# Expert gate logits of a Mamba and two-expert block: sums on VectorE in place of two-column products on TensorE

## The chip, the cores and the metric

One core of one Trainium2 chip. The metric is the device time of one execution in microseconds; the kernel before is given by the median of three runs, and by one profiled execution whose trace is read here. PE is TensorE, DVE VectorE, ACT ScalarE, POOL GpSimd and SP SyncE, whose queue issues most of the loads and stores.

## The reference

The input is x, 16 sequences of 256 tokens of 256 numbers, all in float32. Two residual blocks follow each other:

```
x = x + layernorm(mamba(layernorm(x)))
x = x + layernorm(experts(layernorm(x)))

experts(x):                       # H = 256
    scores = softmax(x @ Wg.T)    # Wg is [2, H]: two logits a token
    first = argmax(scores) == 0
    out0 = gelu(x @ W0a.T + b0a) @ W0b.T + b0b      # hidden size 512
    out1 = relu(x @ W1a.T + b1a) @ W1b.T + b1b
    return out0 where first, out1 elsewhere
```

Both experts are computed for all tokens, and the gate then chooses. The change concerns the two logits, x @ Wg.T; the softmax does not change which one is larger and is left out by both kernels.

## The kernel before

The program is one call of `mamba_block` and one of `expert_block`, each with one instruction stream per engine, written out by hand with semaphores: a wait in a stream holds everything behind it on that engine, and nothing is reordered. A block ends when all its streams have ended. Tokens are worked on in eight passes (`PAIRS`) of two sequences, 512 tokens, which lie as four blocks (`NBC`) of 128 tokens on the partitions, or, transposed, as two tiles (`KT`) of 128 features on the partitions with 512 tokens in a row.

The mamba block takes the first 1640 us. Of it only the loads at its start matter here: SP issues the four quarters of the projection weights (`load_quarter`, line 343; the last one only after `s_wsplit` says that the first stage buffer is free, line 361), and ACT rounds each to `w_hi` (line 821) and DVE takes the rest to `w_lo` (line 939). Near its end, in `experts_norm` (line 1202), DVE normalizes the first pass's tokens in place in `x_in`, and these are transposed and split to `xh_hi` and `xh_lo` for the expert block's first pass.

The expert block computes each matrix product in three parts, high by high, high by low and low by high (`split3`, line 1354), from operands that are split in two. In a pass its engines do this, in the order in which each stream has it:

- PE: eight up tiles (`up`, line 1379), 128 hidden features of one expert by 512 tokens, six products each, into two buffers in turn; tile m waits for ACT's reading of tile m - 2 (`f_act`). Behind up tiles 1 to 4 stands `gate_logits` (line 1369) for one token block each: six products with 128 tokens as weights and two columns of the gate, into `p_gt`. Then the first expert's down products (`down`, line 1391; 48 products in two halves), the transposes of the next pass's normalized tokens, feature tile 0 (`transposes`, line 1360; waits for all of `x_norm`), the first half of the second expert's down products (24), the transposes of feature tile 1, and the second half (24).
- ACT: for each hidden tile the activation into `hid` (line 1443; two buffers in turn, so tile m waits for `h_lo` of tile m - 2) and its rounding to `h_hi` (line 1448); at the end of the pass the rounding of the transposed tokens to `xh_hi` (line 1429); then `second_expert` (line 1431), which scales the second expert's output by the gate.
- DVE (`one_pass`, line 1587): `h_lo` of each tile m (line 1556), and behind it, at fixed tiles, the rest: `combine` of the pass before at m = 0 and 1 (line 1564), its output statistics and variance at m = 2 (lines 1571 to 1579), the input statistics of the next pass at m = 3 (line 1523), `norm_out` of the pass before at m = 4 (line 1584), the next pass's variance `f_ve` at m = 5 (line 1531), and the gate comparison at m = 6 (`gate`, line 1545: a copy of the eight logits a token row from PSUM, `first_wins`, `second_wins`). Then `x_norm` of the next pass (line 1538, four operations), and `xh_lo` (line 1543) when PE and ACT have made its parts.
- POOL: adds the chosen biases to the second expert's output (`add_bias`, line 1480), takes the power -1/2 for the two normalizations (lines 1468 and 1491), adds the residual to the output (line 1494) when `norm_out` is done, and, when the gate is known, scales the two bias rows by it (`choose_bias`, line 1470; eight products and a sum).
- SP: loads `x_in` of the next pass when its reader is done (line 1342), stores the output of the pass before, loads the residual `x_res`. Ahead of the passes it loads the biases, the identity and the gate weights `raw_gt` (lines 1330 to 1333), four numbers on each partition, which DVE splits in `split_gate` (line 1514).

The first pass and the last are written out by themselves, and the six between are a loop (`run`, line 1321).

Of the kernel before, what the change touches and what calls it, by code (L numbers as in the profile page):

```python
# [149 lines left out]
def mamba_block(nc, w_hi, w_lo, u_in, xh_hi, xh_lo, w_up, w_down, u, w_tiles, w_za, z_bias, conv_w, conv_b, d_skip, rms_w, w_out, mats, pick, marks, cs_dram, x1_dram):  # L150

    with ExitStack() as ctx:
# [6 lines left out]
        def sem(name):  # L160
            return ctx.enter_context(nc.semaphore(name))
# [75 lines left out]
        s_first = sem("s_first")  # L237
        s_eln, s_epow = sem("s_eln"), sem("s_epow")
# [102 lines left out]
        def _(sp_):  # L341
# [18 lines left out]
            load_quarter(2)  # L360
            sp_.wait_ge(s_wsplit, 1)
# [66 lines left out]
            sp_.wait_ge(s_x1out, 16 * (PAIRS + 1))  # L428

# [818 lines left out]
def expert_block(nc, w_hi, w_lo, x_in, xh_hi, xh_lo, x1_dram, b_up, b_down, w_gate, mats, out):  # L1248

    with ExitStack() as ctx:  # L1250
# [14 lines left out]
        gt_hi, gt_lo = sb("gt_hi", [P, KT * E], F32R), sb("gt_lo", [P, KT * E], F32R)  # L1265
        raw_gt = sb("raw_gt", [P, KT * E])
# [18 lines left out]
        p_x, p_gt = ps("p_x"), ps("p_gt")  # L1285

        f_small, f_bu, f_wgt = sem("f_small"), sem("f_bu"), sem("f_wgt")
# [4 lines left out]
        f_gl, f_gate = sem("f_gl"), sem("f_gate")  # L1292
# [34 lines left out]
        @block.sync  # L1327
        def _(sp_):
            sp_.sem_inc(f_x, 16)
            sp_.dma_start(bu[:], b_up).then_inc(f_bu, 16)  # L1330
            sp_.dma_start(ident[:], mats[:, 0:P]).then_inc(f_small, 16)
            sp_.dma_start(raw_gt[:], w_gate).then_inc(f_small, 16)  # L1332
            sp_.dma_start(flat(bd), b_down.rearrange("(o n) -> o n", o=1).broadcast_to([P, E * DM])).then_inc(f_small, 16)
            sp_.sem_inc(f_out, 16)

            def store(i):
                sp_.wait_ge(f_sum, i + 1)
                sp_.dma_start(of_pass(out_p, i), y0[:]).then_inc(f_out, 16)

            def one_pass(i):  # L1340
                if not is_last(i):
                    sp_.wait_ge(f_ln, i * 13 + 13)
                    sp_.dma_start(x_in[:], of_pass(x1_p, i + 1)).then_inc(f_x, 16)
                if not is_first(i):
                    store(i - 1)
                sp_.dma_start(x_res[:], of_pass(x1_p, i)).then_inc(f_res, 16)

            run(sp_, one_pass)
            store(PAIRS - 1)
            sp_.wait_ge(f_out, 16 * (PAIRS + 1))  # L1350

        @block.tensor
        def _(pe):
# [72 lines left out]
        def _(act):  # L1426
# [4 lines left out]
            def second_expert(i):  # L1431

                act.wait_ge(f_gate, i * 3 + 3)
# [31 lines left out]
        def _(pool):  # L1465
# [4 lines left out]
            def choose_bias(i):  # L1470

                pool.wait_ge(f_gate, i * 3 + 3)
# [40 lines left out]
        def _(dve):  # L1513
            def split_gate():
                dve.wait_ge(f_small, 16 * 3)
                nc.vector.tensor_copy(gt_hi[:], raw_gt[:]).then_inc(f_wgt, 1)
                dve.wait_ge(f_wgt, 1)
                nc.vector.tensor_tensor(gt_lo[:], raw_gt[:], gt_hi[:].bitcast(F32), ALU.subtract).then_inc(f_wgt, 1)
# [26 lines left out]
            def gate(i):  # L1545

                dve.wait_ge(f_gl, i + 1)
                nc.vector.tensor_copy(flat(logits), p_gt[:, 0:NBC * E]).then_inc(f_gate, 1)
                dve.wait_ge(f_gate, i * 3 + 1)
                nc.vector.tensor_tensor(first_wins[:], logits[:, :, 0], logits[:, :, 1], ALU.is_ge).then_inc(f_gate, 1)  # L1550
                dve.wait_ge(f_gate, i * 3 + 2)
# [35 lines left out]
            def one_pass(i):  # L1587
                for m in range(HT):
                    hidden_lo(i, m)
                    if not is_first(i):  # L1590
# [21 lines left out]
            split_gate()  # L1612
# [8 lines left out]
def program(nc, t, cs_dram, x1_dram, out):  # L1621
    with ExitStack() as ctx:

        w_hi = ctx.enter_context(nc.sbuf_tensor("w_hi", [P, KT, TILES * P], F32R))
# [6 lines left out]
                    cs_dram, x1_dram)  # L1631
        expert_block(nc, w_hi, w_lo, x_in, xh_hi, xh_lo, x1_dram, t["b_up"], t["b_down"], t["w_gate"], t["mats"], out)
# [42 lines left out]
```

## Time and profile before

| | |
|---|---|
| median of three runs | 1878.93 us (1878.62 to 1897.59) |
| the profiled execution's own time | 1879.92 us |
| its span, first to last instruction | 1878.1 us |
| mean granted clock of PE, as a share of 2.4 GHz | 0.798 |
| busy in the whole span: PE, DVE, ACT, POOL | 95%, 58%, 42%, 21% |
| gate products on PE | 192 of 128x2 columns, from 1657.2 to 1847.0 us |

Times in rows are microseconds from the span's start, unless they are marked ns. A row of a timeline has the start, the duration, the engine, the line in the code, the operation, the output tile and the inputs, the shapes, how many it joins (x4), and in brackets the idle time of the engine ahead of it and what ended it. An instruction's duration contains its latency, so the next one on the engine can start before it is over: the step from one start to the next is what a row of like instructions costs. A stall behind another engine's hold on memory is not shown as idle but as a longer duration.

### The profile page before, as it was taken

How to read it: one execution, taken by the hardware profiler on the slowest of the kernel's cores; microseconds unless marked ns; L12 is line 12 of the kernel's file. 1: busy time of each engine (PE TensorE's matmuls, PEld its weight loads, DVE VectorE, ACT ScalarE, POOL GpSimd, SP SyncE). 2: the span in 40 equal slices, each digit the busy share in tenths (PEclk: the TensorE clock that was granted, in tenths of full speed). 3: DMA queues.
4: the chain of work that ended last, by engine and by line, in shares of the span. 5: the costliest groups of instructions: out<-in, count | busy, mean ns of one | idle time of the engine just before them, and what ended most of it. 6: DMA issues, size and time to landing. Idle time of an engine off the chain costs nothing. (4 is left out here: it accounts for less than half of the span.)

```text
span 1878.1 us, 28695 instructions
## 1 busy us (share of the span) xinstructions
PE 1785.3 (95%) x10152; PEld 1498.7 (80%) x10152; DVE 1080.1 (58%) x2025; ACT 793.6 (42%) x1134; POOL 403.0 (21%) x467
## 2 busy tenths in 40 slices
PE   3899999999999999999999999999999999689996
PEld 3688888888888888888888887888878888579996
DVE  7656656564656556655665565556565552346774
ACT  3444454344434444345434542444345333144453
POOL 0111022111210122012201211121102111237666
PEclk9877778787878787878787877878777775589998
DMA  5000000000000000000000000000000002012211
GB/s 162 6 1 13 5 2 19 18 2 6 13 16 9 6 13 12 13 6 13 13 13 6 3 23 13 6 1 25 13 5 2 13 13 68 0 53 67 67 52 38
DMA packets 32595, 38.82 MB, mean 21 GB/s; under 512 B 2394, under 2 KB 31066, under 8 KB 31740
## 3 DMA queue, kind: packets, MB, share of 16 engines
q1 hardware_dynamic: 32240, 35.93, 5.9%
q8 instruction: 88, 1.44, 0.3%
q0 software_dynamic: 224, 1.09, 0.3%
q14 instruction: 43, 0.35, 0.1%
HBM read 28.93 MB, written 9.18 MB: 20 GB/s over the span
## 5 line engine op out<-in xcount | busy, mean ns | idle before, releaser
L1064 DVE SCALAR_TENSOR_TENSOR bc<-p_proj,cw,bc 128x510 f32<-128x510 f32 (+2 forms) x768 | 567.9, 741 | 445.8 <-ACT bc L704 441.2
L857 POOL TENSOR_SCALAR_AFFINE_SELECT decay<-decay 128x512 f32<-128x512 f32 x256 | 164.3, 642 | 1341.0 <-ACT decay L750 1341.0
L704 ACT ACTIVATE bc<-p_proj,cb,cw 128x512 f32<-128x512 f32 x256 | 198.8, 776 | 550.3 <-PE p_proj L436 550.2
L524 PEld LDWEIGHTS p_g<-bc 64*128 64x128 f32 x2048 | 318.4, 235 | 101.5 <-issue 101.3
L524 PE MATMUL p_g<-bc 64*128 64x128 f32 x2048 | 373.6, 335 | 0.0
L537 PEld LDWEIGHTS p_y<-x_tok,mixed 128*128 128x128 f32 x2048 | 299.1, 225 | 28.0 <-issue 10.4
L537 PE MATMUL p_y<-x_tok,mixed 128*128 128x8 f32 x2048 | 320.6, 284 | 0.0
L436 PE MATMUL p_proj<-xh_hi,w_hi 128*128 128x512 f32 x544 | 290.1, 533 | 31.0 <-DVE bc L1064 15.4
L750 ACT ACTIVATE decay<-p_d 128x512 f32<-128x512 f32 x256 | 152.6, 596 | 291.8 <-PE p_d L510 285.1
L436 PE MATMUL p_proj<-xh_hi,w_lo 128*128 128x512 f32 x544 | 264.8, 487 | 0.0
L436 PE MATMUL p_proj<-xh_lo,w_hi 128*128 128x512 f32 x544 | 263.1, 484 | 0.0
L1072 DVE TENSOR_TENSOR mixed<-p_g,decay 128x512 f32<-128x512 f32 x256 | 175.5, 686 | 85.8 <-PE p_g L524 68.6
L436 PEld LDWEIGHTS p_proj<-xh_hi,w_hi 128*128 128x128 f32 x544 | 129.0, 237 | 55.9 <-DVE bc L1064 20.9
L436 PEld LDWEIGHTS p_proj<-xh_hi,w_lo 128*128 128x128 f32 x544 | 132.0, 243 | 34.5
L436 PEld LDWEIGHTS p_proj<-xh_lo,w_hi 128*128 128x128 f32 x544 | 131.4, 241 | 16.4
L713 ACT ACTIVATE bc<-bc 128x1024 f32<-128x1024 f32 x128 | 127.8, 1047 | 0.4
L510 PE MATMUL p_d<-d_mov,d_stat 58*128 58x128 bf16 x1024 | 117.6, 245 | 5.9 <-ACT decay L750 3.6
L580 PEld LDWEIGHTS p_y<-states,bc 128*128 128x128 f32 x512 | 83.7, 233 | 19.8 <-issue 9.4
L580 PE MATMUL p_y<-states,bc 128*128 128x16 f32 x512 | 96.6, 304 | 0.0
L566 PEld LDWEIGHTS p_t<-x_dec,b_tok 128*128 128x128 f32 x512 | 84.5, 228 | 12.6 <-issue 2.9
L510 PEld LDWEIGHTS p_d<-d_mov,d_stat 58*128 58x128 bf16 x1024 | 69.4, 105 | 28.0 <-issue 17.5
L566 PE MATMUL p_t<-x_dec,b_tok 128*128 128x16 f32 x512 | 89.2, 290 | 0.0
(145 smaller groups left out, 2086.3 us busy)
## 6 DMA issues: line engine op xcount, KB each, us to landing
x_in<-u SPq DMA_DIRECT2D x9, 512.0 KB, 3.5
bc<-w_tiles SPq DMA_DIRECT2D x4, 1088.0 KB, 11.1
z_raw<-u SPq DMA_DIRECT2D x8, 512.0 KB, 3.6
x_dram<-u_norm SPq DMA_DIRECT2D x8, 512.0 KB, 2.9
x_in<-x_dram SPq DMA_DIRECT2D x8, 512.0 KB, 3.9
x_res<-x_dram SPq DMA_DIRECT2D x8, 512.0 KB, 4.4
out<-y SPq DMA_DIRECT2D x8, 512.0 KB, 3.0
bc<-w_up SPq DMA_DIRECT2D x1, 1024.0 KB, 5.5
```

The costliest lines, as they stand in the source:

```text
L436: r = nc.tensor.matmul(out, x, y, start=(k == 0 and m == 0), stop=(last and m == 2))
L510: r = nc.tensor.matmul(p_d[:, c * P:(c + 1) * P], d_stat[:, q, c * P:(c + 1) * P], d_mov[:, q % 2, k, c * P:(c + 1) * P], start=True, stop ...
L524: r = nc.tensor.matmul(p_g[g % 2][:, c * P:(c + 1) * P], bc[rows, tb, c * P:(c + 1) * P], bc[rows, tb + 1, c * P:(c + 1) * P], start=True, ...
L537: r = nc.tensor.matmul(p_y[:, c * 64 + k * HDIM:c * 64 + (k + 1) * HDIM], mixed[:, g % NM, c * P:(c + 1) * P], x_tok[:, c, g * HDIM:(g + 1 ...
L566: r = nc.tensor.matmul(t[:, at:at + 2 * HDIM], b_tok[:, j // 2, a * P:(a + 1) * P], x_dec[:, b, (q * QH + 2 * j) * HDIM:(q * QH + 2 * j + ...
L580: r = nc.tensor.matmul(p_y[:, at:at + 2 * HDIM], bc[:, tc_, (2 * b + 1) * P:(2 * b + 2) * P], states[:, j, b, :], start=True, stop=True)
L704: nc.scalar.activation(dst, p_proj[m % 2][:], ACT.Identity, bias=cb[:, m:m + 1], scale=cw[:, m, TAPS - 1:TAPS]).then_inc(s_tap3, 1)
L713: nc.scalar.activation(v, v, ACT.Silu).then_inc(s_silu, 1)
L750: nc.scalar.activation(decay[:, g % NL], p_d[:], ACT.Exp).then_inc(s_exp, 1)
L857: pool.affine_select(out=v, in_=v, compare_op=ALU.is_ge, fill=0.0, base=0, pattern=[[0, NBC], [1, P]], channel_multiplier=-1).then_inc(s_m ...
L1064: nc.vector.scalar_tensor_tensor(out=d3[:, :, shift:], in0=src[:, :, :SEQ - shift], scalar=cw[:, m, w:w + 1], in1=d3[:, :, shift:], op0=AL ...
L1072: nc.vector.tensor_tensor(mixed[:, g % NM], p_g[g % 2][:], decay[:, g % NL], ALU.mult).then_inc(s_m, 1)
```

## The change

The logits are summed on DVE from the normalized tokens themselves, in which each token has its own partition. For each token block and expert one SCALAR_TENSOR_TENSOR multiplies the 256 numbers of a token with the gate row of the expert, which lies on all partitions (`gate_w`), and writes the sum along the row out as the logit; the products go to `gate_x`, which nobody reads. In the first pass the eight sums stand ahead of the pass and read `x_in`; in the others two of them stand behind the work of each of the tiles 0 to 3 and read `x_norm`. PE's gate products, their PSUM bank, the split of the gate weights and the copy of the logits go. The gate weights come in the layout of the products, so the mamba block's SP stream first writes them to DRAM as two plain rows (`gate_rows`), and the expert block's SP stream loads these to all partitions. SP's load of `x_in` for the second pass waits for the first pass's sums, and PE's wait for the small loads moves from the second up tile to the first transposes.

```diff
 # mamba_block, block.sync
             load_quarter(2)
+            for e in range(EXPERTS):
+                sp_.dma_start(gate_rows[e], w_gate.rearrange("p (k e) -> e k p", e=EXPERTS)[e],
+                              allow_slow_non_contiguous=True).then_inc(s_gate, 16)
             sp_.wait_ge(s_wsplit, 1)
             load_quarter(3)
...
             sp_.wait_ge(s_x1out, 16 * (PAIRS + 1))
+            sp_.wait_ge(s_gate, 32)
 # expert_block
-        gt_hi, gt_lo = sb("gt_hi", [P, KT * E], F32R), sb("gt_lo", [P, KT * E], F32R)
-        raw_gt = sb("raw_gt", [P, KT * E])
+        gate_w = sb("gate_w", [P, E, DM])
+        gate_x = sb("gate_x", [P, NBC, E, DM])
 # block.sync
-            sp_.dma_start(raw_gt[:], w_gate).then_inc(f_small, 16)
+            sp_.dma_start(flat(gate_w), gate_rows.rearrange("(o e) k n -> o (e k n)", o=1).broadcast_to([P, E * DM])).then_inc(f_small, 16)
...
                 if not is_last(i):
+                    if is_first(i):
+                        sp_.wait_ge(f_logit, NBC * E)
                     sp_.wait_ge(f_ln, i * 13 + 13)
                     sp_.dma_start(x_in[:], of_pass(x1_p, i + 1)).then_inc(f_x, 16)
 # block.tensor
-            def gate_logits(i, c):
-                if not is_first(i) and c == 0:
-                    pe.wait_ge(f_gate, i * 3)
-                cols = slice(c * P, (c + 1) * P)
-                for k in range(KT):
-                    r = split3(p_gt[:, c * E:(c + 1) * E], xh_hi[:, k, cols], xh_lo[:, k, cols],
-                               gt_hi[:, k * E:(k + 1) * E], gt_lo[:, k * E:(k + 1) * E], k == 0, k == KT - 1)
-                if c == NBC - 1:
-                    r.then_inc(f_gl, 1)
...
                     up(i, m)
-                    if is_first(i) and m == 1:
-                        pe.wait_ge(f_small, 16 * 3)
-                        pe.wait_ge(f_wgt, 2)
-                    if 1 <= m <= NBC:
-                        gate_logits(i, m - 1)
                 down(i, 0, 0)
                 down(i, 0, 1)
+                if is_first(i):
+                    pe.wait_ge(f_small, 16 * 3)
                 if not is_last(i):
                     transposes(i + 1, 0)
 # block.vector
-            def split_gate():
...
+            def gate_logits(i, c):
+
+                source = x_in if is_first(i) else x_norm
+                for e in range(E):
+                    nc.vector.scalar_tensor_tensor(out=gate_x[:, c, e], in0=source[:, c], scalar=1.0, in1=gate_w[:, e],
+                                                   op0=ALU.mult, op1=ALU.mult,
+                                                   accum_out=logits[:, c, e:e + 1]).then_inc(f_logit, 1)
...
             def gate(i):
 
-                dve.wait_ge(f_gl, i + 1)
-                nc.vector.tensor_copy(flat(logits), p_gt[:, 0:NBC * E]).then_inc(f_gate, 1)
-                dve.wait_ge(f_gate, i * 3 + 1)
+                dve.wait_ge(f_logit, i * NBC * E + NBC * E)
                 nc.vector.tensor_tensor(first_wins[:], logits[:, :, 0], logits[:, :, 1], ALU.is_ge).then_inc(f_gate, 1)
...
                         if m == 4:
                             norm_out(i - 1)
+                    if m < NBC and not is_first(i):
+                        gate_logits(i, m)
                     if m == 6:
                         gate(i)
...
-            split_gate()
+            dve.wait_ge(f_small, 16 * 3)
+            for c in range(NBC):
+                gate_logits(0, c)
             run(dve, one_pass)
```

## Rows read from the trace of the kernel before

**Rows 1.** Windows view, a middle expert pass; from PEclk: granted clock, DMA share, GB/s.
```profile
1759.10:1785.30 26.20, 26.20 (x179) 24.08 (x178) 17.38 (x43) 13.22 (x22) 17.85 (x15) 1.00 0.19 60
```

**Rows 2.** Timeline of PE: first products of up tiles 4, 5, 6, 7.
```profile
1740.38 0.48 PE L1357 MATMUL p_up<-xh_hi,w_hi 128*128 128x512 f32 x1
...
1742.43 0.48 PE L1357 MATMUL p_up<-xh_hi,w_hi 128*128 128x512 f32 x1
...
1743.90 0.39 PE L1357 MATMUL p_up<-xh_hi,w_hi 128*128 128x512 f32 x1
...
1745.26 0.39 PE L1357 MATMUL p_up<-xh_hi,w_hi 128*128 128x512 f32 x1
```

**Rows 3.** Timeline of DVE over one middle expert pass (start us, us).
```profile
1762.24 1.10 DVE L1556 TENSOR_TENSOR h_lo<-hid,h_hi 128x512 fp32r<-128x512 f32 x1 [4.46 <-ACT h_hi L1448]
1763.27 0.86 DVE L1564 SCALAR_TENSOR_TENSOR y<-p_dn,first_wins,y 128x256 f32<-128x256 f32 x2
...
1770.67 1.38 DVE L1584 TENSOR_SCALAR y<-y,f_mv,f_rstd 128x256 f32<-128x256 f32 x4
...
1772.97 1.98 DVE L1531 TENSOR_SCALAR f_ve<-f_mv 128x4 f32<-128x4 f32 x1
...
1775.47 0.15 DVE L1548 COPY logits<-p_gt 128x8 f32<-128x8 f32 x1
1775.66 0.16 DVE L1550 TENSOR_TENSOR first_wins<-logits 128x4 f32<-128x4 f32 x1
...
1775.95 0.69 DVE L1556 TENSOR_TENSOR h_lo<-hid,h_hi 128x512 fp32r<-128x512 f32 x1
1776.56 1.96 DVE L1538 TENSOR_SCALAR x_norm<-x_in,f_mv,f_rstd 128x256 f32<-128x256 f32 x4
...
1788.40 1.13 DVE L1556 TENSOR_TENSOR h_lo<-hid,h_hi 128x512 fp32r<-128x512 f32 x1 [4.46 <-ACT h_hi L1448]
```

**Rows 4.** Timeline of PE around the transposes of the same pass.
```profile
1778.32 0.28 PE L1357 MATMUL p_dn<-w_lo,h_hi 128*128 128x256 f32 x1
1778.44 0.28 PE L1357 MATMUL p_dn<-w_hi,h_lo 128*128 128x256 f32 x1
1778.65 0.65 PE L1366 MATMUL p_x<-f_ident,x_norm 128*128 128x128 f32 x4
```

**Rows 5.** Timeline of POOL in the same pass.
```profile
1772.21 2.70 POOL L1494 TENSOR_TENSOR y<-y,x_res 128x1024 f32<-128x1024 f32 x1 [2.47 <-DVE y L1584]
1775.03 1.39 POOL L1468 TENSOR_TENSOR f_rstd<-f_ve,f_mhalf 128x4 f32<-128x4 f32 x1
```

**Rows 6.** View of line 1021: duration in ns, min/median/max.
```profile
L1021 DVE SCALAR_TENSOR_TENSOR sp<-a_log,a_abs x8: 280/370/384, 47.4 to 1387.9; 128x128 f32<-128x128 f32 x8
```

**Rows 7.** Timeline of ACT: a square and its accumulator read.
```profile
1623.93 0.40 ACT L781 ACTIVATE y_sum<-u_norm 128x256 f32<-128x256 f32 x1
1624.23 0.19 ACT L781 ACTIVATION_READ_ACCUMULATOR y_sum<-u_norm 128x1 f32 x1
```

**Rows 8.** Timeline of DVE and PE in the first expert pass.
```profile
1656.72 0.17 DVE L1516 CAST gt_hi<-raw_gt 128x4 fp32r<-128x4 f32 x1 [9.40 <-DMA bd<-b_down]
...
1657.01 0.69 DVE L1556 TENSOR_TENSOR h_lo<-hid,h_hi 128x512 fp32r<-128x512 f32 x1
...
1668.29 0.29 PE L1357 MATMUL p_dn<-w_hi,h_hi 128*128 128x256 f32 x1
```

**Rows 9.** Timeline of ACT in the prologue: the last weight quarter.
```profile
25.43 2.02 ACT L821 ACTIVATE w_hi<-bc 128x2176 fp32r<-128x2176 f32 x1 [0.69 <-DMA bc<-w_tiles]
```

**Rows 10.** Timeline of DVE in the last pass, and the chain that ended last.
```profile
1848.09 0.69 DVE L1556 TENSOR_TENSOR h_lo<-hid,h_hi 128x512 fp32r<-128x512 f32 x1 [0.77 <-ACT h_hi L1448]
...
1854.35 1.18 POOL bias L1475
```

**Rows 11.** Windows view: PE idle behind the transposes, and PE's return.
```profile
1642.00:1644.00 2.00, 0.00 (x0) 0.00 (x0) 0.88 (x4) 0.00 (x0) 1.01 (x1) 0.68 0.00 0
1650.70:1657.00 6.30, 5.49 (x12) 3.80 (x12) 0.24 (x2) 3.20 (x5) 0.00 (x0) 0.55 0.52 147
```

More of the change, by code:

```diff
@@ L147, in expert_weights, with mamba_block @@
     return {"up": (view(w_hi, 0, 0, up), view(w_lo, 0, 0, up)), "dn": (view(w_hi, 0, n, dn), view(w_lo, 0, n, dn))}
-def mamba_block(nc, w_hi, w_lo, u_in, xh_hi, xh_lo, w_up, w_down, u, w_tiles, w_za, z_bias, conv_w, conv_b, d_skip, rms_w, w_out, mats, pick, marks, cs_dram, x1_dram):
+def mamba_block(nc, w_hi, w_lo, u_in, xh_hi, xh_lo, w_up, w_down, u, w_tiles, w_za, z_bias, conv_w, conv_b, d_skip, rms_w, w_out, mats, pick, marks, cs_dram, x1_dram, w_gate, gate_rows):
     with ExitStack() as ctx:
@@ L237, in mamba_block @@
         s_first = sem("s_first")
+        s_gate = sem("s_gate")
         s_eln, s_epow = sem("s_eln"), sem("s_epow")
@@ L1245, in _, with expert_block @@
             take_experts_norm()
-def expert_block(nc, w_hi, w_lo, x_in, xh_hi, xh_lo, x1_dram, b_up, b_down, w_gate, mats, out):
+def expert_block(nc, w_hi, w_lo, x_in, xh_hi, xh_lo, x1_dram, b_up, b_down, gate_rows, mats, out):
     with ExitStack() as ctx:
@@ L1284, in expert_block @@
         p_dn = [[ps(f"p_dn{h}{e}") for e in range(E)] for h in range(2)]
-        p_x, p_gt = ps("p_x"), ps("p_gt")
-        f_small, f_bu, f_wgt = sem("f_small"), sem("f_bu"), sem("f_wgt")
+        p_x = ps("p_x")
+        f_small, f_bu = sem("f_small"), sem("f_bu")
         f_x, f_res, f_out = sem("f_x"), sem("f_res"), sem("f_out")
@@ L1291, in expert_block @@
         f_xhi, f_xlo = sem("f_xhi"), sem("f_xlo")
-        f_gl, f_gate = sem("f_gl"), sem("f_gate")
+        f_logit, f_gate = sem("f_logit"), sem("f_gate")
         f_up, f_act = sem("f_up"), sem("f_act")
@@ L1431, in second_expert @@
             def second_expert(i):
-                act.wait_ge(f_gate, i * 3 + 3)
+                act.wait_ge(f_gate, i * 2 + 2)
                 for c in range(NBC):
@@ L1470, in choose_bias @@
             def choose_bias(i):
-                pool.wait_ge(f_gate, i * 3 + 3)
+                pool.wait_ge(f_gate, i * 2 + 2)
                 pool.sem_inc(f_held, 1)
@@ L1513, in _ @@
         def _(dve):
-            def split_gate():
[L1515 to L1518, printed above, removed]
+            def gate_logits(i, c):
[4 more added lines that the diff above has]
+                                                   accum_out=logits[:, c, e:e + 1]).then_inc(f_logit, 1)
             def norm_stats(i):
@@ L1545, in gate @@
             def gate(i):
-                dve.wait_ge(f_gl, i + 1)
-                nc.vector.tensor_copy(flat(logits), p_gt[:, 0:NBC * E]).then_inc(f_gate, 1)
-                dve.wait_ge(f_gate, i * 3 + 1)
+                dve.wait_ge(f_logit, i * NBC * E + NBC * E)
                 nc.vector.tensor_tensor(first_wins[:], logits[:, :, 0], logits[:, :, 1], ALU.is_ge).then_inc(f_gate, 1)
-                dve.wait_ge(f_gate, i * 3 + 2)
+                dve.wait_ge(f_gate, i * 2 + 1)
                 nc.vector.tensor_scalar(second_wins[:], first_wins[:], -1.0, 1.0, ALU.mult, ALU.add).then_inc(f_gate, 1)
@@ L1622, in program @@
     with ExitStack() as ctx:
+        gate_rows = nc.dram_tensor("gate_rows", (EXPERTS, KT, P), F32, kind="Internal").ap()
         w_hi = ctx.enter_context(nc.sbuf_tensor("w_hi", [P, KT, TILES * P], F32R))
@@ L1630, in program @@
                     t["conv_w"], t["conv_b"], t["d_skip"], t["rms_w"], t["w_out"], t["mats"], t["pick"], t["marks"],
-                    cs_dram, x1_dram)
-        expert_block(nc, w_hi, w_lo, x_in, xh_hi, xh_lo, x1_dram, t["b_up"], t["b_down"], t["w_gate"], t["mats"], out)
+                    cs_dram, x1_dram, t["w_gate"], gate_rows)
+        expert_block(nc, w_hi, w_lo, x_in, xh_hi, xh_lo, x1_dram, t["b_up"], t["b_down"], gate_rows, t["mats"], out)
 def kernel(L0_attn_u, L0_attn_W_in, L0_attn_z_bias, L0_attn_conv_w, L0_attn_conv_b, L0_attn_D, L0_attn_rms_w,
```

## The prediction

> **What bounds the kernel now.** I read the granted clock first, then the windows pass by pass over the expert stage, then the timelines of PE and DVE inside one pass, and last the tail.
>
> The change touches only the expert stage, about the last 230 us, and a little of the prologue. In a middle pass of that stage (there are six alike, and a first and a last) PE is busy for all 26.20 us, at the granted clock 1.00, that is 2.4 GHz, while DVE is busy for 17.38 [rows 1]. By shares alone PE is the bound and DVE has 8.8 us to spare. The timelines say otherwise. DVE's work of a pass is one unbroken run: the first `h_lo` starts at 1762.24, after 4.46 us of idle, and the last of four `x_norm` operations ends at 1776.56 + 1.96 = 1778.52, and between them no row shows a wait [rows 3]. PE's down products step by 0.12 us; the last before the transposes starts at 1778.44, and the transposes, which read `x_norm`, start at 1778.65, that is 0.21 later and 0.13 after `x_norm` ends [rows 4]. So two loops close at the same point within 0.1 us: PE's own work, and a loop of DVE's run (16.3 us) and what follows from `x_norm` back to the next first `h_lo` (transposes, the second expert's down products, up tile 0, its two ACT operations), 1788.40 - 1778.52 = 9.9 us. The period 1788.40 - 1762.24 = 26.16 [rows 3] is both. Whatever lengthens DVE's run lengthens the pass, and whatever shortens PE alone gains nothing.
>
> **What the change removes.** An up tile with gate products behind it takes 1742.43 - 1740.38 = 2.05 us, one without 1745.26 - 1743.90 = 1.36 [rows 2]: 0.69 a group, four groups in a pass, 2.75 us, in eight passes 22.0. In the middle passes PE only comes to the transposes 2.75 us earlier and waits there. On DVE the copy of the logits out of PSUM goes, 1775.66 - 1775.47 = 0.19 a pass [rows 3]. The gate comparison then waits for DVE's own sums, long done at tile 6.
>
> **What it adds to DVE.** Eight sums a pass, each a SCALAR_TENSOR_TENSOR of 128x256 with two inputs in SBUF and an accumulator written out, two behind each of the tiles 0 to 3, inside the run. None is in the trace, so the step d of one is bounded. An `h_lo` (128x512, both inputs in SBUF) steps by 1776.56 - 1775.95 = 0.61 [rows 3]. The same instruction on 128 columns takes 0.28 at least [rows 6], against `h_lo`'s 0.69: 0.41 for 384 columns, 1.07 ns each, so 256 columns fewer are 0.27 less and a sum steps by 0.34. That is the low end, with a free accumulator. What an accumulator costs is seen on ACT alone: an accumulator read of 0.19 follows each square, and starts 0.30 after it [rows 7]; the 0.19 overlaps what comes next by about 0.09, so it adds 0.10. I take d = 0.34 + 0.10 = 0.44. High end: the combine operations, the same instruction at this size, take 0.86 for two, 0.43 [rows 3], and a small DVE operation 0.17 [rows 8] that hides nowhere: 0.60. I take 0.44 because the sum is nearest to `h_lo` in operands.
>
> Middle passes: 8 x 0.44 - 0.19 = 3.33 each, six of them 20.0 (bounds 2.53 to 4.61, so 15.2 to 27.7). Is there slack in the run that could swallow this? The one long stall is `f_ve`, 1.98 [rows 3], which waits for POOL's addition of the residual, 1772.21 + 2.70 = 1774.91 [rows 5]; but that addition starts when `norm_out` ends (1770.67 + 1.38), so both move together and the stall stays. The sums stand ahead of it. ACT's waits for `h_lo` (the `hid` buffer two tiles back) make PE's up tiles wait in turn; that costs nothing, as PE has 23.4 us of work left in a pass of 29.5 and its 48 down products ahead of the transposes (5.8 us at the step of 0.12) still end before the later `x_norm`.
>
> A rule of the Trainium skill bears on the sums against POOL: "SBUF — State Buffer", § Who interferes with whom, says that a DVE instruction with two SBUF inputs contends with a GpSimd instruction that reads SBUF, the later one standing still for the whole of the other. POOL's power operation (1.39 us) would be met by the sums of tiles 2 or 3 once a pass, and by the rule the sum would be up to 6 x 1.4 = 8 us more, about 1909. The row agrees for the long additions (`f_ve`), but for the power operation it doesn't: `h_lo` at 1775.95 takes its plain 0.69 beside the one from 1775.03 to 1776.42 [rows 3, 5]. I add nothing.
>
> **First pass.** Its eight sums stand ahead of the pass, behind the wait for the small loads, which ends at 1656.72 [rows 8]. The gate rows are now 256 KB to all partitions instead of 2 KB, but the next `x_in` and `x_res` loads, which shared the queue with them, now stand behind SP's new wait for these sums; I take the same landing. Queued behind the sums is all of DVE's first pass: the first `h_lo` moves from 1657.01 [rows 8] to 1656.72 + 3.52 = 1660.24. Up tile 4 waits for it through ACT, and tiles 4 to 7 then run at the pace 1.36 [rows 2]: 1660.24 + 0.61 + about 0.7 (half a pace, ACT) + 4 x 1.36 = 1667.0 against 1668.29, where the down products start now [rows 8]. That gains 1.3, of which I count half, 0.7, since a later landing takes it away; from +1.3 us gained to 2.8 lost (below, the clock). The load of `x_in` for pass 1 moves from SP's front to about 1660, and is needed 4 us later by statistics that have slack to `x_norm` of this pass; 0.
>
> **Last pass and tail.** Behind the last gate comparison stand POOL's eight bias products from 1854.35 on [rows 10], and they end the kernel. DVE's run of this pass has one wait that goes, 0.77 ahead of the fifth `h_lo` [rows 10]: 8 x 0.44 - 0.77 - 0.19 = 2.6 later (1.8 to 3.8).
>
> **Prologue.** Two loads of 256 single elements, DRAM to DRAM, are issued on SP between the third weight quarter and its wait for the first; queued behind are the fourth quarter and the next input load. ACT waits 0.69 for that quarter now [rows 9]. I count 0, up to 2 us if they hold the queue. The wait at the end of the block for them costs nothing after 1.6 ms.
>
> **Sum.** 20.0 + 2.6 - 0.7 = 21.9. The profiled execution took 1879.92, 1.0 above the median 1878.93, so I put it on the median: 1878.93 + 21.9 = 1900.8. Low: 15.2 + 1.8 - 1.3 = 15.7, 1894.6; high: 27.7 + 3.8 + 2.8 + 2 = 36.3, 1915.2.
>
> **Rivals.** (a) PE is the bound and DVE's sums fit its 8.8 us of idle: 22.0 less, 1857. For it stand the shares [rows 1]; it decides if the transposes do not wait for `x_norm`, so that the loop is PE's 23.4 us. Against it: the 0.13 behind `x_norm`'s end and the unbroken run. Chance 0.05. The row speaks against it: at half rate 128 columns would take 0.28 + 0.13 = 0.41, and all eight lie at 0.28 to 0.38 [rows 6]. Chance 0.10. The Trainium skill, "Vector Engine (DVE) Microarchitecture Reference", § 7, states this as a rule, with no port left for the accumulator, and those rows carry none. (d) PE's waits, 2.75 + 3.33 = 6.1 us a pass, let its clock fall. It fell from 1.00 in 1642 to 1644, with PE idle [rows 11], and stood at 0.55 when PE came back, where twelve up products took 5.5 us instead of 2.7: 2.8 lost. A fall ahead of up tile 7 is absorbed by the wait behind it; one at the transposes lies on the loop, whose PE work from there is 6.6 us. If half of that runs at 1.2 GHz, 3.3 a pass, 6 x 3.3 = 20 more, 1921. Chance 0.09.
>
> **How the numbers follow.** My forecast, d between 0.40 and 0.60 with the clock held, has 0.55. About 1%, 18.8 us, is what a measurement of this kernel can tell from no change; slower by more needs 1897.7. The forecast, (c) and (d) give 0.74 there, (b) 0.21 within, (a) 0.05 faster. The range, 1893 to 1916, takes in both bounds and leaves (a) and (d) out.
>
> **What would show it.** Right: a pass of about 29.5 us; DVE's run about 19.6 us; PE idle by about 6 us a pass in all, ahead of the last up tiles and of the transposes; the 64 sums stepping by 0.44; the first down product of pass 0 at or a little before 1668.3; POOL's last bias chain 2 to 3 us later against its pass. Wrong: a pass of 26 us or less with PE unbroken (a); sums of 0.7 (c); a granted clock under 1.00 in the passes together with slow down products (d); a `norm_out` or gate that starts earlier than the sums allow, which would mean slack that I did not see.

## The result, and the profile after

The changed kernel takes 1915.9 us, the median of ten runs, against 1879.6 for ten runs of the kernel before beside it: a ratio of 1.0199, with a 95% interval of 1.0153 to 1.0245. Slower was forecast, but by 21.9 us; it is about 36. The profiled execution took 1918.35 us with a span of 1916.6, that is 38.5 more than the span of before.

The first thing to read is where in the span these 38.5 us lie, since single runs of one kernel differ by up to 2% (1866 to 1899 for the kernel before), most of it in the mamba stage: in the traces of e3 to e12 (the experiments below), whose mamba stage has the code of before, that stage's last store comes between 1627 and 1672. Three marks divide the span: SP's load of `x_in` for the second mamba pass, SP's store of the last mamba pass (behind it is the expert stage), and the first `h_lo` of each expert pass on DVE.

| profiled execution | before | after | difference |
|---|---|---|---|
| load of `x_in` for the second mamba pass | 165.34 | 181.39 | +16.05 |
| from there to the last store of the mamba stage | 1481.78 | 1485.01 | +3.2 |
| that store to the first `h_lo` of the second expert pass | 36.64 | 34.66 | -2.0 |
| six middle expert passes | 156.82 | 176.72 | +19.9 |
| from there to the end | 37.52 | 38.82 | +1.3 |

**Prologue.** This is the timeline of SP, with the two new loads between the third and the fourth weight quarter, and below it that of ACT, which turns the quarters into `w_hi`:

```profile
13.29 1.43 SPq L346 DMA_DIRECT2D bc<-w_tiles  x1
14.77 6.44 SPq L363 DMA_DIRECT2D gate_rows<-w_gate  x2
21.25 0.96 SPq L346 DMA_DIRECT2D bc<-w_tiles  x1
```

```profile
23.86 2.02 ACT L826 ACTIVATE w_hi<-bc 128x2176 fp32r<-128x2176 f32 x1 [4.26 <-DMA bc<-w_tiles]
40.31 2.02 ACT L826 ACTIVATE w_hi<-bc 128x2176 fp32r<-128x2176 f32 x1 [14.42 <-DMA bc<-w_tiles]
```

SP needs 6.44 us to issue two loads of 1 KB each, and ACT then waits 14.42 us for the quarter that was issued behind them, where it waited 0.69 [rows 9]. The last `w_hi` starts 14.9 us later. The 16.05 at the next pass's load is a difference of single runs: the kernels without the loads (before, e3 to e12) issue it anywhere from 165.3 to 180.3, at granted clocks ahead of it (20 to 165 us) of 0.87 and 0.76. So only the 14.9 is read here as the loads' price. What PE's clock adds to it is not separated: PE did nothing from 30 to 45 us, and between 45 and 50, when its work came back, its granted clock was 0.50.

**Middle passes.** The windows view from first `h_lo` to first `h_lo`, to be read against [rows 1]:

```profile
1701.06:1730.89 29.83, 25.51 (x154) 22.54 (x153) 19.46 (x58) 13.21 (x23) 17.50 (x14) 0.94 0.19 53
1730.89:1760.73 29.84, 25.52 (x154) 22.57 (x153) 19.46 (x59) 13.22 (x23) 17.48 (x14) 0.94 0.18 53
1760.73:1789.02 28.29, 24.00 (x154) 21.00 (x153) 19.45 (x58) 13.19 (x23) 16.83 (x14) 1.00 0.19 56
1789.02:1819.34 30.32, 25.80 (x154) 22.55 (x153) 19.94 (x58) 13.24 (x23) 18.14 (x15) 0.94 0.18 52
1819.34:1847.64 28.30, 24.00 (x154) 21.05 (x153) 19.45 (x59) 13.23 (x23) 16.85 (x14) 1.00 0.19 56
1847.64:1877.78 30.14, 25.64 (x153) 22.41 (x152) 19.90 (x58) 13.22 (x23) 18.10 (x15) 0.94 0.12 35
```

There are two kinds of pass: two of 28.3 us at the granted clock 1.00, and four of 30 at 0.94. PE has waits in both now. The timeline of PE shows the longest of them, ahead of the transposes (where [rows 4] show none), and the chain of waits shows what follows it in a pass of either kind (start, duration):

```profile
1749.46 0.65 PE L1373 MATMUL p_x<-f_ident,x_norm 128*128 128x128 f32 x4 [2.23 <-DVE x_norm L1534]
...
1779.29 0.65 PE L1373 MATMUL p_x<-f_ident,x_norm 128*128 128x128 f32 x4 [2.19 <-DVE x_norm L1534]
...
1808.07 0.65 PE L1373 MATMUL p_x<-f_ident,x_norm 128*128 128x128 f32 x4 [2.21 <-DVE x_norm L1534]
...
1808.95 0.41 PE L1364 MATMUL p_dn<-w_hi,h_hi 128*128 128x256 f32 x1
```

```profile
1750.12 4.37 PE p_dn L1364 x24
...
1779.95 2.84 PE p_dn L1364 x24
```

Where the clock fell, behind a wait of 2.2 us, 12 to 16 of the 24 down products behind the transposes took 0.41 us instead of 0.28, and in the pass shown the 24 took 4.37 instead of 2.84: 1.5 us on the path.

On DVE the timeline of a pass with the clock at 1.00 answers [rows 3], and the view of the sums' line gives each one's duration (minimum, median and maximum in ns):

```profile
1760.73 0.69 DVE L1550 TENSOR_TENSOR h_lo<-hid,h_hi 128x512 fp32r<-128x512 f32 x1 [4.44 <-ACT h_hi L1442]
...
1762.12 0.42 DVE L1512 SCALAR_TENSOR_TENSOR gate_x<-x_norm,gate_w 128x256 f32<-128x256 f32 x1
1762.46 0.09 DVE L1512 DVE_READ_ACCUMULATOR gate_x<-x_norm,gate_w 128x1 f32 x1
1762.46 0.42 DVE L1512 SCALAR_TENSOR_TENSOR gate_x<-x_norm,gate_w 128x256 f32<-128x256 f32 x1
1762.81 0.09 DVE L1512 DVE_READ_ACCUMULATOR gate_x<-x_norm,gate_w 128x1 f32 x1
...
1773.73 1.97 DVE L1527 TENSOR_SCALAR f_ve<-f_mv 128x4 f32<-128x4 f32 x1
...
1777.30 1.86 DVE L1534 TENSOR_SCALAR x_norm<-x_in,f_mv,f_rstd 128x256 f32<-128x256 f32 x4
```

```profile
L1512 DVE SCALAR_TENSOR_TENSOR gate_x<-x_norm,gate_w x56: 407/418/428, 1702.5 to 1886.5; 128x256 f32<-128x256 f32 x56
L1512 DVE DVE_READ_ACCUMULATOR gate_x<-x_norm,gate_w x56: 75/82/94, 1702.8 to 1886.9; 128x1 f32 x56
```

A sum steps by 0.345 us (1762.12 to 1762.46, 1762.46 to 1762.81). The accumulator's read starts with the next instruction and costs no time of its own. `f_ve`'s stall of 1.97 stayed, as the prediction had it. From the first `h_lo` to the end of `x_norm` are 18.4 us here, 16.3 in [rows 3], and the pass is longer by the same 2.1. The last part of that run is POOL's as much as DVE's: the chain that ended last goes from `norm_out` over POOL's addition (2.67) and power (1.40) to `x_norm`, which starts 0.13 behind the power. The sums stand ahead of `norm_out`, so they lengthen both.

**Tail.** The last pass's first bias product on POOL starts at 1892.74, 14.96 us behind that pass's first `h_lo`; before it was 1854.35 [rows 10] and 13.77. It is 1.2 late.

### The profile page after: what moved, and what is told of

Read it like the earlier page. It is cut to its first block and busy times, and to the rows that moved or that the text cites. A ratio compares the mean times of both kernels' runs of the same rounds, so it can differ in the third digit from the quotient of the medians.

```text
span 1916.6 us, 28425 instructions
## 1 busy us (share of the span) xinstructions
PE 1781.5 (93%) x9960; PEld 1486.8 (78%) x9960; DVE 1098.9 (57%) x2143; ACT 793.7 (41%) x1134; POOL 401.1 (21%) x467
## 5 line engine op out<-in xcount | busy, mean ns | idle before, releaser
L542 PEld LDWEIGHTS p_y<-x_tok,mixed 128*128 128x128 f32 x2048 | 300.8, 226 | 28.2 <-issue 11.0
L441 PEld LDWEIGHTS p_proj<-xh_hi,w_hi 128*128 128x128 f32 x544 | 129.8, 239 | 69.5 <-DVE bc L1069 19.9
L585 PEld LDWEIGHTS p_y<-states,bc 128*128 128x128 f32 x512 | 84.1, 234 | 19.9 <-issue 9.6
```

The source lines that it names most:

```text
L441: r = nc.tensor.matmul(out, x, y, start=(k == 0 and m == 0), stop=(last and m == 2))
L542: r = nc.tensor.matmul(p_y[:, c * 64 + k * HDIM:c * 64 + (k + 1) * HDIM], mixed[:, g % NM, c * P:(c + 1) * P], x_tok[:, c, g * HDIM:(g + 1 ...
L585: r = nc.tensor.matmul(p_y[:, at:at + 2 * HDIM], bc[:, tc_, (2 * b + 1) * P:(2 * b + 2) * P], states[:, j, b, :], start=True, stop=True)
```

## The experiments

The theory behind the first four: the prologue pays about 16 us for the two loads, and the middle passes pay twice, for the sums and for a clock that PE's new waits let fall. All stage times are of profiled executions, as in the table above.

**e1: the kernel before with the two loads alone.**

```diff
             load_quarter(2)
+            for e in range(EXPERTS):
+                sp_.dma_start(gate_rows[e], w_gate.rearrange("p (k e) -> e k p", e=EXPERTS)[e], ...)
             sp_.wait_ge(s_wsplit, 1)
             load_quarter(3)
```

> The kernel before with the two DRAM-to-DRAM loads of the gate rows added to SP's prologue and nothing else; nobody reads what they write. Theory (the two loads hold the queue in front of the last weight quarter): ACT's w_hi of the last quarter starts at about 40 us instead of 25.43, with an idle time of about 14 ahead of it; the whole execution is about 16 us longer (ratio about 1.008); the expert stage stays at 231 us. Rival (the prediction's term, 0 to 2 us): w_hi at 25 to 27, ratio 1.000 to 1.001, and the 16 us in the changed kernel came from elsewhere.

Measured: ratio 1.0080 (1.0032 to 1.0127); expert stage 231.1 us. The timeline of ACT:

```profile
39.60 2.02 ACT L826 ACTIVATE w_hi<-bc 128x2176 fp32r<-128x2176 f32 x1 [13.40 <-DMA bc<-w_tiles]
```

The prologue's loss is the two loads' alone. The queue's packets show what they are (queue, packets, MB, share of the engines; the changed kernel has the same number of packets):

```profile
q1 hardware_dynamic: 32756, 35.93, 6.3%
```

The kernel before has 32240. The 516 more carry 512 numbers of 4 bytes: nearly every number travels as a packet of its own. The Trainium skill, "DMA: Bandwidth & Descriptors", § Rules for kernel authors, has this as a rule: a last dimension that is not contiguous becomes one descriptor per element and is to be rearranged. The trace agrees: 516 packets for 512 numbers.

**e2: the loads one place later.** They stand behind `load_quarter(3)` instead of ahead of its wait.

```diff
-            for e in range(EXPERTS):
-                sp_.dma_start(gate_rows[e], ...)
             sp_.wait_ge(s_wsplit, 1)
             load_quarter(3)
+            for e in range(EXPERTS):
+                sp_.dma_start(gate_rows[e], ...)
```

> The changed kernel with the two loads issued behind the last weight quarter instead of ahead of it. Theory (what is queued behind them pays): w_hi of the last quarter back at 25 to 27 us, the store of the last mamba pass at about 1650 instead of 1666, the expert stage still 250 us, in all about 16 us less than the changed kernel, 1899 (ratio to before about 1.010). Rival (the small packets disturb all that is in flight on the DMA engines, ahead of them too): w_hi at 35 to 40, no gain.

Measured: the store at 1646.98, expert stage 249.9, ratio 1.0150 (1.0085 to 1.0215). The timeline of ACT:

```profile
25.64 2.02 ACT L826 ACTIVATE w_hi<-bc 128x2176 fp32r<-128x2176 f32 x1 [0.57 <-DMA bc<-w_tiles]
```

The same loads cost the quarter nothing when it stands ahead of them. They hold up what is queued behind, not what is in flight: the input load that now follows them landed 16.3 us after its issue, against 7.8 in the kernel before, and no engine waited for it. The ratio misses the expected 1.010, and its interval overlaps those of the changed kernel and of e3, so the gain is read from the quarter and not from the whole times.

**e3: no staging.** The gate weights go to all partitions as they lie, and two DVE copies order them.

```diff
-            sp_.dma_start(flat(gate_w), gate_rows...broadcast_to([P, E * DM])).then_inc(f_small, 16)
+            sp_.dma_start(gate_raw[:], w_gate.rearrange("(o p) n -> o (p n)", o=1).broadcast_to([P, E * DM])).then_inc(f_small, 16)
...
+            for e in range(E):
+                nc.vector.tensor_copy(gate_w[:, e]..., gate_raw[:].rearrange("o (p k e) -> o e k p", ...)[:, e]).then_inc(f_wgt, 1)
```

> The changed kernel without the staging through DRAM: the gate weights go to all partitions as they lie (512 numbers a partition, whole), and two DVE copies ahead of the first sums put them in order. Theory: mamba stage as in the kernel before (w_hi at 25.4), the expert stage longer than the changed kernel's by the two copies at most, 250 to 251 us, total about 1899. Rival (the 16 us come from something else in the changed program): total 1910 or more.

Measured: the last `w_hi` at 26.06, expert stage 250.7 (middle passes 176.3), ratio 1.0117 (1.0057 to 1.0178). Together e1 and e3 give 1.0080 x 1.0117 = 1.0198, beside the change's 1.0199; that they agree so closely is luck, since each factor is known to half a per cent, and e2 in e3's place would give 1.0231. Its store came at 1659.1, in code equal to that of before there; such differences of the mamba stage are the scatter of single runs, and only the stages can be compared closely.

**e4: PE's gate products kept.** Four groups of them stand behind up tiles 1 to 4 again; nobody reads what they give.

```diff
                     up(i, m)
+                    if 1 <= m <= NBC:
+                        gate_products(i, m - 1)
```

> The kernel of e3 with PE's gate products of before kept beside the sums, their results unused. Theory (PE's idle time lets the clock fall in four of six middle passes and that lengthens them): granted clock 1.00 in all six, down products x24 after the transposes at 2.84 in each, middle passes 28.8 us each or 173 in all instead of 176.8 us, total about 4 us less than e3 in spite of 22 us more work on PE. Rival 1 (the clock follows something else): four passes still at 0.94, 176.8. Rival 2 (PE's work counts): passes of 30 us or more, 180 in all and upward.

Measured: middle passes 175.1 (28.3, 30.3, 29.8, 28.3, 30.2, 28.2), ratio 1.0117 (1.0027 to 1.0207). The theory missed: three passes still fell to 0.94. Rival 2 is out too: a pass that held the clock takes 28.3 with 26.2 us of PE work as with 24.0, so PE does not set the pass. The timeline of PE suggests why the clock fell: the products filled the waits ahead of the up tiles, but the one at the transposes is nearly as long as before (2.0 to 2.2).

```profile
1839.35 0.65 PE L1372 MATMUL p_x<-f_ident,x_norm 128*128 128x128 f32 x4 [2.19 <-DVE x_norm L1542]
```

(The first pass ran at the clock 0.79 here, and the expert stage is 257.6 mostly for that reason; e7 has the same.)

**e9: the wait at the transposes filled.** The theory after e4 is narrower: it is that wait.

```diff
                 if not is_last(i):
+                    for n in range(16):
+                        nc.tensor.matmul(p_idle[:, 0:DM], h_hi[:, 0, 0:P], dn_hi[:, 0], start=True, stop=True)
                     transposes(i + 1, 0)
```

> The kernel of e3 with 16 further products (128x256, into a bank that nobody reads) ahead of the transposes of each pass, to fill 1.9 of the 2.2 us that PE waits there. Theory (that wait lets the clock fall): granted clock 1.00 in all middle passes, each 28.3 us, 170 in all instead of 176.3; expert stage about 244. Rival 1 (the clock follows PE's idle time in all, 1.66 and 0.41 ahead of up tiles too): still 0.94 in three or four, 175 or more. Rival 2 (the products lengthen PE's path): 30 and more in every pass.

Measured: clock 1.00 in all six, middle passes 172.0 instead of 176.3, expert stage 248.5, ratio 1.0136 (1.0066 to 1.0207). Windows of the first two middle passes, and the timeline of PE at the transposes:

```profile
1685.70:1714.00 28.30, 25.87 (x169) 22.91 (x169) 19.43 (x59) 13.18 (x23) 16.89 (x14) 1.00 0.20 56
1714.00:1742.70 28.70, 26.09 (x169) 22.87 (x169) 19.88 (x58) 13.17 (x23) 17.40 (x15) 1.00 0.18 55
```

```profile
1759.39 2.05 PE L1406 MATMUL p_idle<-w_hi,h_hi 128*128 128x256 f32 x16
1761.76 0.65 PE L1368 MATMUL p_x<-f_ident,x_norm 128*128 128x128 f32 x4 [0.32 <-DVE x_norm L1531]
```

More work on PE makes the kernel's passes shorter, because 2.05 us of useless products stand where PE waited 2.2. The waits ahead of the up tiles (1.67 and 0.42) are still there, so rival 1 is out. The time expected was 170; the passes settle at 28.8, not 28.3, since from the second on the first `h_lo` meets POOL's last addition again and takes about 1.18 instead of 0.69, as it took 1.10 before [rows 3].

This splits the middle passes: 172.0 - 156.8 = 15.2 us for the sums, and 176.7 - 172.0 = 4.7 for the clock. The 4.7 is a net figure: the slow products alone are 4 x 1.5 = 6, and e9 loses some of that again at the first `h_lo`.

**e8: half the sums.** One sum a block over the difference of the gate rows, compared with zero.

```diff
-                for e in range(E):
-                    nc.vector.scalar_tensor_tensor(out=gate_x[:, c, e], ..., in1=gate_w[:, e], ...)
+                nc.vector.scalar_tensor_tensor(out=gate_x[:, c, 0], ..., in1=gate_w[:, 1], ...)
...
-                nc.vector.tensor_tensor(first_wins[:], logits[:, :, 0], logits[:, :, 1], ALU.is_ge)
+                nc.vector.tensor_scalar(first_wins[:], logits[:, :, 0], 0.0, None, ALU.is_ge)
```

> The kernel of e3 with one sum a token block instead of two, over the difference of the two gate rows (made once on DVE), and the comparison against zero: four sums a pass fewer, all still in DVE's run. Theory (a sum lengthens the pass by its step of 0.345, and PE's wait at the transposes, 1.4 us shorter, no longer lets the clock fall): passes of 26.9 to 27.4, clock 1.00 in all, middle passes 162 to 164 in all instead of 176.3, expert stage about 237. Rival (the passes are set by POOL's chain or by the clock): 28 or more a pass, 168 or more.

Measured: middle passes 163.7, clock 1.00 in all, expert stage 235.9, ratio 1.0114 (1.0030 to 1.0199; its traced mamba stage ended at 1664.5, against 1647.1 before, in equal code). Against e9, where the clock holds as well, 24 sums fewer are 172.0 - 163.7 = 8.3 us, 0.35 each: the step of a sum. One pass in the windows view:

```profile
1753.37:1780.77 27.40, 24.13 (x153) 21.03 (x153) 18.54 (x51) 13.22 (x23) 17.47 (x15) 1.00 0.20 57
```

**e5: all sums in DVE's longest gap**, behind the second `xh_lo`.

```diff
-                    if m < NBC and not is_first(i):
-                        gate_logits(i, m)
...
                     for k in range(KT):
                         norm_lo(i + 1, k)
+                    for c in range(NBC):
+                        gate_logits(i + 1, c)
```

> The kernel of e3 with all sums of a pass moved out of DVE's run into the idle time behind the second xh_lo (4.5 us there, 2.8 wanted). Theory (only what stands inside DVE's run counts): the run is 16.1 us again and a pass 26.0 where PE's clock holds; middle passes 156 us in all, or up to 162 if the wait at the transposes, which stays, lets the clock fall in four of six as in e3 (1.5 each); expert stage 230 to 236 us instead of 250.7. Rival (eight sums cost what they cost wherever they stand): middle passes 170 or more.

Measured: middle passes 169.0, all at the clock 1.00 and 28.2 us, expert stage 241.8, ratio 1.0010 (0.9951 to 1.0069). Neither the theory's number nor its rival's reason holds. The timelines of DVE and of POOL at the same time:

```profile
1741.10 0.41 DVE L1507 SCALAR_TENSOR_TENSOR gate_x<-x_norm,gate_w 128x256 f32<-128x256 f32 x1
...
1741.44 2.61 DVE L1507 SCALAR_TENSOR_TENSOR gate_x<-x_norm,gate_w 128x256 f32<-128x256 f32 x1
...
1743.99 1.52 DVE L1507 SCALAR_TENSOR_TENSOR gate_x<-x_norm,gate_w 128x256 f32<-128x256 f32 x1
...
1745.44 1.50 DVE L1507 SCALAR_TENSOR_TENSOR gate_x<-x_norm,gate_w 128x256 f32<-128x256 f32 x1
```

```profile
1741.14 2.63 POOL L1467 TENSOR_TENSOR bias<-bias 128x1024 f32<-128x1024 f32 x1
1743.94 2.72 POOL L1474 TENSOR_TENSOR y<-y,bias 128x512 f32<-128x512 f32 x2 [0.17 <-POOL bias L1467]
```

DVE was idle there because the first `h_lo` was not ready; POOL was adding. Three sums stand still through one addition each and take 5.63 us together instead of 1.25. Here the rule of "SBUF — State Buffer", § Who interferes with whom (the Trainium skill: the later of a two-input DVE instruction and a GpSimd instruction that reads SBUF stands still for the whole of the other), agrees with the trace for these additions.

**e10: four sums in each of the two earlier gaps**, behind `x_norm` and behind the first `xh_lo`, where POOL makes bias products.

```diff
                     for k in range(KT):
+                        dve.wait_ge(f_ln, i * 13 + 26)
+                        for c in (2 * k, 2 * k + 1):
+                            gate_logits(i + 1, c)
                         norm_lo(i + 1, k)
```

> The kernel of e3 with the sums of the next pass out of DVE's run, four behind x_norm and four behind the first xh_lo, that is, ahead of POOL's additions and in gaps of 1.45 and 2.59 us. Theory (e5 lost because three sums stood behind POOL's additions, 2.61, 1.52 and 1.50 instead of 0.42 each): all sums at 0.42, DVE's run 16.1 us, passes of 26.0 where PE's clock holds; PE waits about 2.6 us at the transposes, more than in e3, so the clock falls in three to five of six passes at 1.5 each: middle passes 160 to 164. Rival 1 (the clock holds): 156. Rival 2 (the sums lie on the way from x_norm to xh_lo): 168 or more.

Measured: middle passes 154.8 (25.9 each), clock 1.00 in all, expert stage 228.7 against 231.0, ratio 0.9989 (0.9943 to 1.0035). A middle pass in the windows view, DVE's timeline, and PE's at the transposes:

```profile
1719.20:1745.10 25.90, 23.66 (x154) 21.19 (x153) 20.34 (x59) 13.25 (x23) 19.00 (x15) 1.00 0.21 61
```

```profile
1733.34 1.87 DVE L1529 TENSOR_SCALAR x_norm<-x_in,f_mv,f_rstd 128x256 f32<-128x256 f32 x4
1735.24 0.57 DVE L1507 SCALAR_TENSOR_TENSOR gate_x<-x_norm,gate_w 128x256 f32<-128x256 f32 x1
...
1739.93 0.69 DVE L1534 TENSOR_TENSOR xh_lo<-p_x,xh_hi 128x512 fp32r<-128x512 f32 x1 [0.71 <-ACT xh_hi L1418]
```

```profile
1735.34 0.65 PE L1368 MATMUL p_x<-f_ident,x_norm 128*128 128x128 f32 x4 [1.53 <-DVE x_norm L1529]
```

The sums of these passes cost nothing now: they are out of DVE's run and ahead of POOL's additions, six of the eight at 0.41 to 0.42 and two at about 0.6. The second `xh_lo` still waits for ACT, so they delay nothing. The clock held in the six middle passes (the first pass ran at 0.93), against the theory and with rival 1: PE's wait at the transposes is 1.5 us here, not 2.6.

**e11: e10 with the filling products of e9.**

```diff
                 if not is_last(i):
+                    for n in range(16):
+                        nc.tensor.matmul(p_idle[:, 0:DM], h_hi[:, 0, 0:P], dn_hi[:, 0], start=True, stop=True)
                     transposes(i + 1, 0)
```

> The kernel of e10 with the 16 filling products of e9 ahead of the transposes. Theory (both costs of the change gone): granted clock 1.00 in all passes, 26.0 a pass, middle passes 156 in all, expert stage 227 to 229 us against 231 before; total 2 to 4 us under the kernel before (ratio 0.998 to 0.999), which the scatter of the whole times can't tell from no change. Rival (the clock falls all the same): 160 or more in the middle passes.

Measured: middle passes 159.3, expert stage 235.9, ratio 1.0032 (0.9994 to 1.0071). The middle passes are 4.5 us worse than e10's; the ratios overlap. The clock is 1.00, as it was without them, and PE no longer waits ahead of the transposes: 2.05 us of filling exceed the 1.5 that it waited, and the first `h_lo` moves so as to stand still behind POOL (1.66 us in DVE's timeline, 0.69 in e10's). Here the filling was longer than the wait, and the clock had no need of it.

**e6 and e7: the next pass's variance ahead of `norm_out`** on DVE, and its power on POOL ahead of the residual addition, in e5 and in the kernel before.

```diff
                         if m == 4:
+                            if not is_last(i):
+                                norm_variance(i + 1)
                             norm_out(i - 1)
...
                 pool.tensor_tensor(rstd2[:], ve2[:], mhalf[:], ALU.pow).then_inc(f_pow2, 1)
+                between()
```

(`between` is the next pass's `norm_pow`.)

> The kernel of e5 with the next pass's variance put ahead of norm_out, and its power on POOL ahead of the residual addition. Theory (DVE's run sets the pass, and the 1.9 us of f_ve behind POOL's addition go out of it): passes of 24.2 to 24.6 us, middle passes 145 to 148 in all, expert stage about 220, total about 10 us under the kernel before (ratio 0.994). Rival 1: POOL's chain (power, addition, eight bias products, two additions) sets the pass at about 26, total as e5. Rival 2: f_ve's stall goes to another DVE instruction, total as e5.

> The kernel before with the same two moves as e6 and its gate products on PE. Theory (two loops close at one point, so shortening DVE's alone gains nothing): passes 26.1, middle passes 156 to 157, ratio 1.00. Rival (DVE's run alone set the pass): 24.3 a pass, 146 in all, 11 us less.

Measured: e6 171.4 in the middle passes, ratio 1.0070 (1.0023 to 1.0116); e7 159.3, ratio 1.0029 (0.9968 to 1.0091). Both gain nothing and lose 2.4 in the middle passes (in e6 three of the six also ran at 0.94). In e7's timeline of DVE `f_ve` is quick, and the two `h_lo` behind it take 3.50 us instead of 1.28; in e6 it is the gate comparison, 2.37 instead of 0.15. That is e6's rival 2.

```profile
1741.11 0.17 DVE L1532 TENSOR_SCALAR f_ve<-f_mv 128x4 f32<-128x4 f32 x1
...
1742.49 3.50 DVE L1557 TENSOR_TENSOR h_lo<-hid,h_hi 128x512 fp32r<-128x512 f32 x2
```

**e12: e10 with e8's single sum a block**, that is, e10's edit over this one:

```diff
-                for e in range(E):
-                    nc.vector.scalar_tensor_tensor(out=gate_x[:, c, e], ..., in1=gate_w[:, e], ...)
+                nc.vector.scalar_tensor_tensor(out=gate_x[:, c, 0], ..., in1=gate_w[:, 1], ...)
```

> The kernel of e10 with the single sum a block of e8, two behind x_norm and two behind the first xh_lo. Theory: the sums are already off every path, so the middle passes stay at e10's 154.8 us (25.9 a pass, clock 1.00); only the sums ahead of the first pass get shorter, by 1.4 less the 0.3 of the difference: expert stage 227 to 228 against 228.7 in e10 and 231.0 before; the total 3 to 4 us under the kernel before (ratio 0.998), within the scatter. Rival (the sums in the gaps still cost something through POOL, whose bias products they lengthen): middle passes under 153.

Measured: expert stage 227.4, the least of all, middle passes 156.3, ratio 0.9904 (0.9839 to 0.9968). The stage is 3.6 us, 0.2% of the time, under the kernel before; more than that is not to be credited to it, as the rest of the program is the same. The middle passes missed by 1.5: the first `h_lo` starts while POOL's second addition is under way and takes 1.3 us, where in e10 it starts just ahead of that addition and takes 0.69.

## Why the prediction was right and wrong

- **Two loops that close at one point: right.** PE's 2.75 us a pass came back as waits (0.4, 1.7 and 2.2 us), and what DVE's run gained in length the pass gained, though less than forecast: with the clock at 1.00 the run is 18.4 us and not 19.6, the pass 28.3 and not 29.5, and PE idles 4.3 us and not 6. e4 shows that PE does not set the changed pass, e8 that the length of DVE's run does (0.35 us a sum). In e10, with PE at 23.7 us of work and the sums outside the run, a pass is 25.9, where PE's own work had been 26.2. That 25.9 is not DVE's alone: `x_norm` starts 0.14 behind POOL's power, and the chain that ended last runs in good part over POOL's additions and bias products, so which of the two engines sets it is not shown. That PE alone would hold the kernel before at 26.2 stays argued as well: the chain of its profile lies on PE there, but e7, which was to show it, only handed its stall on.
- **The step of a sum: mis-sized.** Taken as 0.44, it is 0.345. The low bound, worked out from `h_lo` and the small SCALAR_TENSOR_TENSOR as 0.34, was right, and the 0.10 for the accumulator, carried over from ACT [rows 7], was not there. Rival (b)'s premise held, not its time. The low bound of the middle passes was 15.2 us, and with the clock held (e9) they cost 15.2; a good part of that closeness is chance, as e9's passes also differ by what the first `h_lo` loses to POOL.
- **Rival (c) failed.** A sum of 256 columns takes 0.418 with its accumulator, no more than the full rate of `h_lo` (0.69 for 512 columns, less 0.27 for 256, is 0.42). The half-rate rule of the Trainium skill, "Vector Engine (DVE) Microarchitecture Reference", § 7, does not hold for these sums.
- **The clock: rival (d) partly came true.** It was set at 0.09 and left out of the forecast. The clock fell at the transposes, where the rival put it, in four of six passes and at 1.5 us rather than 3.3 (e9 shows that the wait there is the cause). That is 4.7 us net.
- **The middle passes' 20.0 us: right only as a sum.** 19.9 was measured, of which the sums are 15.2 and the clock 4.7. Two errors cancelled.
- **First pass and tail: small misses.** -2.0 instead of -0.7: the first down product comes 19.3 us behind the last store of the mamba stage, 21.2 before, a gain of 1.9 where 1.3 was worked out and half of it counted. And +1.3 instead of 2.6; with the step at 0.345 the tail's own formula gives 1.8.
- **POOL's power operation does not stall the sums: right.** The sums beside it kept 0.42. The `f_ve` that the prediction set beside the rule of the Trainium skill, "SBUF — State Buffer", § Who interferes with whom, has one input, and so is no case of two inputs; e5's sums are, and stood still.
- **The prologue: this step failed.** "I count 0, up to 2 us if they hold the queue." They do hold the queue, and it costs 14.9 us at the quarter (14.2 in e1, whose ratio of 1.0080 is 15 us, with an interval from 6 to 24). The row of before showed only how ACT stood to the quarter (a wait of 0.69, so no slack at all), and nothing bounded how long two loads of single numbers keep what is queued behind them; it was priced by its bytes. This term accounts for what the forecast missed: 15 + 19.2 = 34 of the 36 us between the medians. That the other terms measured 19.2 where 21.9 was forecast is partly luck, by the two errors above.

Left open: behind which waits of PE the clock falls. Ahead of the transposes it fell in three or four of six passes behind 2.0 to 2.2 us (the changed kernel, e2, e3, e4), never behind 0.3 or 1.5 (e9, e5, e10), and behind 1.85 in three of six in e6 but in none in e8.

## What to carry to other kernels

Price a load by its elements and by what is queued behind it, not by its bytes: a 2 KB rearrangement in DRAM cost about as much as all sums of the middle passes (15 us), and one place later in the queue it no longer held the weights up. When work leaves PE for DVE, find DVE's unbroken run and put the new work in a gap outside it, then look at what POOL does in that gap. A wait that a change opens on PE can cost again as a slower clock for what follows, here 1.5 us in a pass.

## What was not expected of the hardware

- 512 numbers of 4 bytes, moved from DRAM to DRAM in two loads, put off the use of a 1 MB load queued behind them by 14.9 us (14.2 in e1).
- The accumulator that each sum writes out is a second row of 0.08 us, which lies wholly under the next instruction.
- Moving `f_ve` away from POOL's residual addition did not end DVE's stall but handed it to `h_lo` (e7) or to the gate comparison (e6). In e5 the additions at the end of a pass stopped three sums in place of the first `h_lo`. POOL's bias products, of 0.9 us each, which read SBUF too, lengthened single sums of e10 only from 0.41 to about 0.6, and were themselves lengthened to 1.25: there the rule of the Trainium skill, "SBUF — State Buffer", § Who interferes with whom, by which a sum would stand still for a whole product, goes further than the rows.
- 2.05 us of useless products a pass made the six passes 4.2 us shorter in all (e9 against e3).
